# Attention on one core: the norm of the next rows and one split moved from VectorE to GpSimd, one copy from ScalarE to VectorE, one group of transposes moved ahead of a projection

## The chip, the cores and the metric

The kernel runs on one core of one Trainium2 chip. The metric is the device time of one execution in microseconds; the time before is the median of three runs, 1403.37 us (1401.46 to 1404.17).

## The reference

One layer of a language model over 64 sequences of 128 tokens, model width 256, all in float32. Cut to what matters here:

```
h = W[x] + 2.0 * (A[x] @ B)                        # rank 16
n = (h - mean) / sqrt(var + 1e-5)
q, k, v = n @ Wq.T, n @ Wk.T, n @ Wv.T              # 16 heads of 16
p = softmax(causal(q @ k.T / 4))
h = h + (p @ v) @ Wo.T
h = h + FFN(norm(h))                                # shared expert + top 4 of 16 routed experts
```

## The kernel before

The kernel has two blocks with a join of all engines between them. `attention_block` takes the first half of the time, `expert_block` the second. The change lies wholly in `attention_block`.

**Tiling.** The 64 sequences go in 32 pairs; body `i` of each engine works on pair `i`, sequences `a = 2i` and `b = 2i + 1`. The bodies are unrolled in Python. Each engine has its own list of work, in an order written out by hand; between the engines there are only semaphores. All is software-pipelined: in body `i` TensorE also makes q, k and v of pair `i+1`, and VectorE embeds pair `i+2`.

**Precision.** A matmul in full precision is done as three passes over a rounded high part and a rounded remainder, so each operand is written twice: the high part (by ScalarE, or by a cast) and the low part (source minus high part). "Splitting" is this pair of operations.

**The stages of one sequence.** TensorE makes scores (L393). VectorE adds the mask and takes the row's extreme (`mask_scores`, L534; groups 0 to 3 of four heads). ScalarE takes the exponential with its row sum (`exponents`, L724). TensorE transposes the four heads of a group into a PSUM bank, even groups into `turn_ps[0]`, odd ones into `turn_ps[1]` (`turn_probs`, L404). The bank is copied to `probs_T`, even groups by ScalarE (`copy_turned`, L731), odd ones by VectorE (L608). TensorE applies them to v (`attend`, L423). VectorE scales the result by the reciprocal of the sums (`norm_attention`, L552 and L554) and splits it (`split_attention`, L559 and L561). TensorE projects it (`project_out`, L432), and VectorE adds it to `h` (`add_attention`, L603).

**The next pair's rows.** In the second half of body `i` VectorE embeds pair `i+2` from `lora` (TensorE, L339): `embed` (L576, L581) and `average` (L588, L591). GpSimd takes the power -0.5 (`root`, L285). VectorE normalises into `xn` (`norm`, L598). At the head of body `i+1` TensorE transposes `xn` into `misc_ps` (`turn_x`, L348), ScalarE writes the high part (`high_x`, L753), VectorE the low part (`low_x`, L615), and TensorE makes k and then q (`project_k`, `project_q`, both L357), which ScalarE and VectorE split (L765, L758; L622, L630).

**Order around the change.** TensorE at the head of a body: transposes of groups 0 and 1 of `a`, half of the scores of `b`, `turn_x`, `project_out` of the sequence before, transposes of group 2, `project_k`, transposes of group 3. VectorE at the tail of a body: mask of group 2 of the next sequence, `embed`, `average`, `norm_attention(b)`, `norm(i+2)`, `split_attention(b)`, mask of group 3; the next body begins with `low_x`. ScalarE at the head: copy of the turned group 0, exponentials of group 2, `high_x`, exponentials of group 3. GpSimd per body: split of one piece of the experts' weights (L291, L293), `root(i+2)`, then the four indirect gathers of pair `i+3` (L275, L279). GpSimd's list ends with `ln_root` (L157, L159), the power for the first four sequences' second norm; ScalarE's list ends with `ln_norm` (L166), which waits for it.

Of the kernel before, what the change touches and what calls it, by code (L numbers as in the profile page):

```python
# [16 lines left out]
ALU = mybir.AluOpType  # L17
# [64 lines left out]
def need(eng, sem, count):  # L82

    if not isinstance(count, int) or count > 0:
        eng.wait_ge(sem, count)
# [85 lines left out]
def attention_block(nc, ctx, h, ffn_hi, ffn_lo, ident, ln, idx_d, emb_d, lora_a_d, lora_b_d, attn_w_d, ffn_w_d,  # L171
# [94 lines left out]
    @block.gpsimd  # L266
    def _(pool):
        def gather(pair):

            need(pool, embedded, 2 * pair)  # L270
            nc.gpsimd.tensor_copy(idx_pair[:], idx[:, bass.ds(2 * pair, 2)]).then_inc(idx_copied, 1)
            need_before(pool, idx_in, 16, (idx_copied, pair + 1))
            for s in range(2):
                at = bass.IndirectOffsetOnAxis(ap=idx_pair[:, s:s + 1], axis=0)
                nc.gpsimd.indirect_dma_start(out=a_rows[:, s, 0:RANK], out_offset=None, in_=lora_a_d,  # L275
                                             in_offset=at).then_inc(a_in, 16)
            for s in range(2):
                at = bass.IndirectOffsetOnAxis(ap=idx_pair[:, s:s + 1], axis=0)
                nc.gpsimd.indirect_dma_start(out=emb_rows[:, s, :], out_offset=None, in_=emb_d,  # L279
                                             in_offset=at).then_inc(rows_in, 16)  # L280

        def root(pair):

            pool.wait_ge(eps_added, pair + 1)
            nc.gpsimd.tensor_tensor(rstd[:], var_eps[:], minus_half[:], ALU.pow).then_inc(rstd_ready, 1)  # L285

        def split_piece(i):

            at = bass.ds(i * PIECE, PIECE)
            pool.wait_ge(piece_in, 16 * (i + 1))  # L290
            nc.gpsimd.tensor_copy(ffn_hi[:, at], piece[:]).then_inc(piece_hi, 1)  # L291
            pool.wait_ge(piece_hi, i + 1)
            nc.gpsimd.tensor_tensor(ffn_lo[:, at], piece[:], ffn_hi[:, at].bitcast(F32),  # L293
                                    ALU.subtract).then_inc(piece_lo, 1)

        nc.gpsimd.memset(xn[:, 0, :], 0.0).then_inc(zeros_set, 1)
        nc.gpsimd.memset(a_rows, 0.0).then_inc(zeros_set, 1)
        nc.gpsimd.memset(minus_half[:], -0.5).then_inc(zeros_set, 1)
        nc.gpsimd.memset(v_wide[:], 0.0).then_inc(zeros_set, 1)
        nc.gpsimd.memset(recip[:], 0.0).then_inc(zeros_set, 1)  # L300
        pool.wait_ge(zeros_set, 5)
        pool.wait_ge(idx_in, 16)
        gather(0)
        root(0)
        gather(1)
        root(1)
        gather(2)

        def body(i, roots=True, gathers=True):
            split_piece(i)  # L310
            if roots:
                root(i + 2)
            if gathers:
                gather(i + 3)

        body(0)
        for i in range(1, PAIRS - 3):
            body(i)
        body(PAIRS - 3, gathers=False)
        body(PAIRS - 2, roots=False, gathers=False)  # L320
        body(PAIRS - 1, roots=False, gathers=False)
        nc.gpsimd.memset(ln["minus_half"][:], -0.5).then_inc(ln["half_set"], 1)
        pool.wait_ge(ln["half_set"], 1)
        ln_root(nc, pool, ln, 0)

    @block.tensor
    def _(pe):
# [132 lines left out]
        def body(i, first=False, following=True, after=True):  # L460

            a, b, before = 2 * i, 2 * i + 1, 2 * i - 1
            need(pe, turn_even_out, 4 * i)
            turn_probs(a, 0)
            if following:
                pe.wait_ge(embedded, 2 * i + 4)
            else:
                pe.wait_ge(turn_odd_out, 4 * i)
            turn_probs(a, 1)
            scores(b, 1, 0)  # L470
            if following:
                turn_x(i + 1)
            if not first:
                project_out(before)
            pe.wait_ge(turn_even_out, 2 * a + 1)
            turn_probs(a, 2)
            if following:
                project_k(i + 1)
            pe.wait_ge(turn_odd_out, 2 * a + 1)
            turn_probs(a, 3)  # L480
            if first:
                pe.wait_ge(a_out, 2)
            turn_recip(a)
            scores(b, 1, 1)
            if following:
                project_q(i + 1)
            attend(a, 0)

            if following:
                pe.wait_ge(q_hi, i + 2)  # L490
                pe.wait_ge(q_lo, i + 2)
            else:
                pe.wait_ge(turn_even_out, 2 * a + 2)
            turn_probs(b, 0)
            pe.wait_ge(turn_odd_out, 2 * a + 2)
            turn_probs(b, 1)
            if following:
                qk_read(i + 1)
                scores(b + 1, 0, 0)
            if after:  # L500
                pe.wait_ge(attn_normed, a + 1)
                turn_a(i + 2)
            project_out(a)
            if following:
                project_v(i + 1)
            pe.wait_ge(turn_even_out, 2 * b + 1)
            turn_probs(b, 2)
            pe.wait_ge(turn_odd_out, 2 * b + 1)
            turn_probs(b, 3)
            if after:  # L510
                pe.wait_ge(a_out, i + 3)
            turn_recip(b)
            if following:
                scores(b + 1, 0, 1)
            if after:
                lora(i + 2)
            attend(b, 1)
# [9 lines left out]
    def _(dve):  # L527
# [21 lines left out]
        def norm_attention(n):  # L549

            dve.wait_ge(attn_done, n + 1)
            nc.vector.tensor_copy(recip_rows[:], attn_ps[:, D:2 * D]).then_inc(recip_rows_out, 1)  # L552
            dve.wait_ge(recip_rows_out, n + 1)
            nc.vector.tensor_tensor(attn[:], attn_ps[:, 0:D], recip_rows[:], ALU.mult).then_inc(attn_normed, 1)  # L554

        def split_attention(n):
# [26 lines left out]
        def average(pair):  # L583

            for s in range(2):
                n = 2 * pair + s
                dve.wait_ge(stats_done, n + 1)
                nc.vector.bn_aggr(mean_var[:, s, :], stats[:, s, :]).then_inc(mv_done, 1)  # L588
            dve.wait_ge(mv_done, 2 * pair + 2)
            need(dve, rstd_ready, pair)  # L590
            nc.vector.tensor_scalar(var_eps[:], mean_var[:, :, 1], EPS, None, ALU.add).then_inc(eps_added, 1)  # L591
# [13 lines left out]
        def copy_turned(n, g):  # L605
            dve.wait_ge(turned, 4 * n + g + 1)
            need(dve, attn_done, n)
            nc.vector.tensor_copy(probs_T[:, 4 * g:4 * g + 4, :],  # L608
                                  turn_ps[1][:].rearrange("p (j q) -> p j q", j=4)).then_inc(turn_odd_out, 1)

        def low_x(pair):
            dve.wait_ge(x_turned, pair + 1)
# [47 lines left out]
        mask_scores(0, 2)  # L660
        norm(1)
        mask_scores(0, 3)

        def body(i, first=False, following=True, after=True):
            a, b, before = 2 * i, 2 * i + 1, 2 * i - 1
            if following:
                low_x(i + 1)
            copy_turned(a, 1)
            mask_scores(b, 0)
            if not first:  # L670
                add_attention(before)
            invert_sums(a)
            mask_scores(b, 1)
            copy_turned(a, 3)
            turn_recip(a)
            mask_scores(b, 2, 3)
            if following:
                low_q(i + 1)
                low_k(i + 1)
            else:  # L680
                dve.wait_ge(added, SEQS - 2)
                ln_measure(nc, ln, 0)
                ln_average(nc, dve, ln, 0)
                ln_spread(nc, dve, ln, 0)

            norm_attention(a)
            split_attention(a)
            copy_turned(b, 1)
            if following:
                mask_scores(b + 1, 0, 1)  # L690
            if after:
                low_a(i + 2)
            add_attention(a)
            invert_sums(b)
            copy_turned(b, 3)
            turn_recip(b)
            if following:
                mask_scores(b + 1, 2)
            if after:
                embed(i + 2)  # L700
                average(i + 2)
            norm_attention(b)
            if after:
                norm(i + 2)
            split_attention(b)
            if following:
                mask_scores(b + 1, 3)

# [8 lines left out]
    def _(act):  # L717
# [65 lines left out]

        def body(i, following=True, after=True):
            a, b = 2 * i, 2 * i + 1
            copy_turned(a, 0)
            exponents(a, 2)
            if following:
                high_x(i + 1)
# [966 lines left out]
```

## Time and profile before

| quantity | value |
|---|---|
| median of 3 runs | 1403.37 us |
| the profiled execution | 1402.75 us |
| its span | 1401.0 us |
| TensorE busy | 1337.3 us (95%) |
| VectorE busy | 1081.3 us (77%) |
| ScalarE busy | 941.4 us (67%) |
| GpSimd busy | 595.1 us (42%) |

A span is the time from the first to the last record of the profiled execution. A busy share is an average over two blocks with different limits: VectorE is busy nine tenths of the time in the attention and six or seven tenths in the experts. "Issue" as releaser means that the profile saw no semaphore event that ended the idle time. TensorE appears as PE (matmuls) and PEld (weight loads, which run ahead of the matmuls and show better when the engine really waited).

### The profile page before, as it was taken

The numbers are of one execution on the slowest core, as the hardware profiler recorded it, in microseconds if no ns is written. First come the engines' busy times: TensorE is split into PE (matmuls) and PEld (weight loads), VectorE is DVE, ScalarE is ACT, GpSimd is POOL, SyncE is SP. The second block draws the span as 40 slices with busy tenths as digits, with TensorE's granted clock in tenths as the row PEclk, the third lists the DMA queues.
The fourth block names the chain that finished last, engine by engine and source line by source line (L and its number), as shares of the span: only waits on it lengthen the run. The fifth ranks groups of instructions, "written<-read, shape, count | busy, mean of one in ns | idle before, by whom it ended". The sixth has DMA issues, their size and how long they took to land.

```text
span 1401.0 us, 37326 instructions
## 1 busy us (share of the span) xinstructions
PE 1337.3 (95%) x11076; PEld 1148.8 (82%) x11076; DVE 1081.3 (77%) x4760; ACT 941.4 (67%) x3316; POOL 595.1 (42%) x690
## 2 busy tenths in 40 slices
PE   4999999999999999999799999998999999999996
PEld 4888888888888888887688888887888888888885
DVE  4899999999999999999577777778666555655563
ACT  3898889889888988898555555554545545545443
POOL 4233233223322332330145454545537876565565
PEclk9999999999999999999799999999999999999998
DMA  1010011001001100110012222222246776666664
GB/s 56 26 27 18 22 26 26 15 26 26 23 18 26 26 18 22 27 26 6 9 58 93 85 78 77 89 78 77 101 101 119 132 119 108 104 106 105 101 109 58
DMA packets 66866, 83.11 MB, mean 59 GB/s; under 512 B 10193, under 2 KB 59761, under 8 KB 66545
## 3 DMA queue, kind: packets, MB, share of 16 engines
q0 software_dynamic: 32384, 47.29, 17.8%
q1 hardware_dynamic: 34288, 33.43, 9.0%
q8 instruction: 98, 1.61, 0.5%
q14 instruction: 96, 0.78, 0.2%
HBM read 33.94 MB, written 46.74 MB: 58 GB/s over the span
## 4 chain that ended last, share of the span: by engine, by line
PE 45%; DMA 3%; DVE 2%; issue 1%; ACT 1%; POOL 0%; POOLq 0%; ACTq 0%; DVEq 0%
PE gate_ps L1213 12%; PE gate_ps L1141 6%; PE up_ps L1141 6%; PE out_ps L1237 6%; PE out_ps L1153 6%; DMA out<-silu,xs 3%; PE up_ps L1226 2%; PE misc_ps L1107 2%; PE misc_ps L1100 1%; PE misc_ps L1199 1%; PE aux_ps L1199 1%; PE aux_ps L1123 1%; POOL out L1036 0%; PE aux_ps L1114 0%; PE aux_ps L1126 0%
## 5 line engine op out<-in xcount | busy, mean ns | idle before, releaser
L724 ACT ACTIVATE probs<-probs,neg_max 128x128 f32<-128x128 f32 x1024 | 396.4, 391 | 24.0 <-DVE recip L542 17.1
L1036 POOL DMA_INDIRECT out<-silu,xs x140 | 216.4, 1546 | 137.5 <-ACT silu L1670 100.1
L534 DVE CUSTOM_DVE_ANT_0 probs<-scores_ps,mask 128x128 f32<-128x128 f32 x1024 | 228.3, 281 | 11.3 <-issue 10.3
L724 ACT ACTIVATION_READ_ACCUMULATOR probs<-probs,neg_max 128x1 f32 x1024 | 194.6, 190 | 0.0
L1213 PE MATMUL gate_ps<-ffn_hi,xT 128*128 x560 | 193.2, 405 | 0.2 <-DVE xT L1527 0.2
L285 POOL TENSOR_TENSOR rstd<-var_eps,minus_half 128x2 f32<-128x2 f32 x32 | 23.2, 725 | 386.5 <-DVE var_eps L591 386.5
L404 PE MATMUL turn_ps<-ident,probs 128*128 128x128 f32 x1024 | 149.0, 278 | 6.3 <-ACT probs L724 3.8
L404 PEld LDWEIGHTS turn_ps<-ident,probs 128*128 128x128 f32 x1024 | 113.3, 142 | 26.8 <-issue 26.4
L1670 ACT ACTIVATE silu<-out_ps 128x256 f32<-128x256 f32 x140 | 53.9, 385 | 121.1 <-DMA out<-silu,xs 107.2
L393 PE MATMUL scores_ps<-kT,qT 32*128 32x256 f32 x1536 | 124.3, 293 | 6.6 <-issue 5.6
L1213 PEld LDWEIGHTS gate_ps<-ffn_hi,xT 128*128 128x128 f32 x560 | 105.3, 188 | 21.2 <-issue 0.4
L393 PEld LDWEIGHTS scores_ps<-kT,qT 32*128 32x128 f32 x1536 | 99.4, 184 | 28.1 <-issue 23.0
L1527 DVE TENSOR_TENSOR xT<-misc_ps,xT 128x256 fp32r<-128x256 f32 x70 | 29.7, 425 | 113.0 <-ACT xT L1655 113.0
L1213 PE MATMUL gate_ps<-ffn_lo,xT 128*128 x280 | 110.9, 396 | 0.0
L731 ACT ACTIVATE probs_T<-turn_ps 128x512 f32<-128x512 f32 x128 | 75.8, 592 | 39.3 <-PE turn_ps L404 34.5
L1660 ACT ACTIVATE silu<-gate_ps 128x256 f32<-128x256 f32 x140 | 55.5, 398 | 67.2 <-PE gate_ps L1213 64.2
L608 DVE COPY probs_T<-turn_ps 128x512 f32<-128x512 f32 x128 | 87.8, 686 | 9.8 <-PE turn_ps L404 9.8
L996 POOL DMA_INDIRECT expert_rows<-later_rows,slot_int x80 | 79.3, 991 | 23.9 <-issue 18.3
L1625 ACT ACTIVATE hid_hi<-hid 128x512 fp32r<-128x512 f32 x64 | 40.4, 631 | 69.7 <-DVE hid L1396 69.5
L1141 PE MATMUL gate_ps<-xT,ffn_hi 128*128 128x512 f32 x256 | 83.1, 406 | 1.2 <-DVE xT L1274 1.2
L1237 PE MATMUL out_ps<-ffn_hi,hid_hi 128*128 x280 | 79.5, 284 | 3.4 <-DVE hid_lo L1545 3.3
L534 DVE DVE_READ_ACCUMULATOR2_ANT neg_max<- 128x1 f32 x1024 | 82.4, 80 | 0.1
(201 smaller groups left out, 3621.9 us busy)
## 6 DMA issues: line engine op xcount, KB each, us to landing
xs<-expert_rows SPq DMA_DIRECT2D x140, 132.0 KB, 2.3
out<-h SPq DMA_DIRECT2D x16, 512.0 KB, 3.1
piece<-in_ffn_w SPq DMA_DIRECT2D x32, 144.0 KB, 2.1
out<-silu,xs POOLq DMA_INDIRECT x140
expert_rows<-later_rows,slot_int POOLq DMA_INDIRECT x80, 2.4
probs<-in_attn_w SPq DMA_DIRECT2D x1, 1024.0 KB, 5.3
first_rows<-in_lora_a,idx_pair POOLq DMA_INDIRECT x64
first_rows<-in_emb,idx_pair POOLq DMA_INDIRECT x64, 2.8
```

Source lines behind the costliest of these rows:

```text
L393: mm = nc.tensor.matmul(scores_ps[g][:, c * 2 * P:(c + 1) * 2 * P].rearrange("p (e k) -> p e k", e=2), qT[r:r + 32, a, c, s * P:(s + 1) * ...
L404: mm = nc.tensor.transpose(turn_ps[g % 2][:, j * P:(j + 1) * P], probs[:, 4 * g + j, :], ident[:])
L534: last = nc.vector.tensor_tensor_reduce(probs[:, 4 * g + j, :], scores_ps[g][:, j * P:(j + 1) * P], mask[:], 1.0, NEVER, ALU.add, ALU.min, ...
L608: nc.vector.tensor_copy(probs_T[:, 4 * g:4 * g + 4, :], turn_ps[1][:].rearrange("p (j q) -> p j q", j=4)).then_inc(turn_odd_out, 1)
L724: last = nc.scalar.activation(probs[:, j, :], probs[:, j, :], ACT.Exp, bias=neg_max[:, j:j + 1], scale=-1.0, accum_out=sums[:, j:j + 1])
L731: nc.scalar.activation(probs_T[:, 4 * g:4 * g + 4, :], turn_ps[0][:].rearrange("p (j q) -> p j q", j=4), ACT.Copy).then_inc(turn_even_out, 1)
L996: nc.gpsimd.indirect_dma_start(out=rows_d, out_offset=at, in_=rows[b][:, t, :], in_offset=None).then_inc(scattered[b] if k else first_in, 16)
L1036: nc.gpsimd.indirect_dma_start(out=out_d, out_offset=at, in_=silu[:, t % 2, D:2 * D], in_offset=None, compute_op=ALU.add).then_inc(result_ ...
L1141: mm = nc.tensor.matmul(ps[:], w[a][:, k, c * P:(c + 1) * P], xT[:, parity, b, k, :], start=(k == 0 and n == 0), stop=(k == KC - 1 and n = ...
L1153: mm = nc.tensor.matmul(out_ps[t // 2][:, (t % 2) * D:(t % 2 + 1) * D], hid_r[a][:, p % 2, t * P:(t + 1) * P], down_w[b][:, CH_ROUTED + p, :],
L1213: mm = nc.tensor.matmul(gate_ps[t % 2][:].rearrange("p (w n) -> p w n", w=2), xT[:, 0, a, k, at:at + P], both_w[b][:, :, k, bass.ds(column ...
L1237: mm = nc.tensor.matmul(out_ps[t % 2][:, 0:D], mid[a][:, t % 2, c * P:(c + 1) * P], whole[b][:, bass.ds(2 * column + (DOWN_AT + c * D), D) ...
```

## The change

Four edits. `norm(i+2)` of bodies 0 to 29 goes from VectorE to GpSimd, right behind `root(i+2)`. `split_attention` of each second sequence (`b`) goes from VectorE to GpSimd, behind that norm and ahead of the gathers. The copy of the turned group 0 of each first sequence (`a`) goes from ScalarE to VectorE, to the tail of the body before. On TensorE the transposes of group 2 of `a` go ahead of `project_out`. VectorE gets two guards in existing functions: `norm_attention` waits for the split before, `average` for the norm before.

```diff
@@ gpsimd
+        def norm(pair):
+            pool.wait_ge(rstd_ready, pair + 1)
+            pool.wait_ge(x_turned, pair)
+            for s in range(2):
+                nc.gpsimd.tensor_scalar(xn[:, s, :], h[:, 2 * pair + s, :], mean_var[:, s, 0:1], rstd[:, s:s + 1],
+                                        ALU.subtract, ALU.mult).then_inc(normed, 1)
+
+        def split_attention(n):
+            pool.wait_ge(attn_normed, n + 1)
+            pool.wait_ge(out_done, n)
+            nc.gpsimd.tensor_copy(attn_r[:, 0, :], attn[:]).then_inc(attn_hi, 1)
+            pool.wait_ge(attn_hi, n + 1)
+            nc.gpsimd.tensor_tensor(attn_r[:, 1, :], attn[:], attn_r[:, 0, :].bitcast(F32),
+                                    ALU.subtract).then_inc(attn_lo, 1)
@@ gpsimd body
             split_piece(i)
             if roots:
                 root(i + 2)
+                norm(i + 2)
+            split_attention(2 * i + 1)
             if gathers:
                 gather(i + 3)
@@ tensor body
             if following:
                 turn_x(i + 1)
+            pe.wait_ge(turn_even_out, 2 * a + 1)
+            turn_probs(a, 2)
             if not first:
                 project_out(before)
-            pe.wait_ge(turn_even_out, 2 * a + 1)
-            turn_probs(a, 2)
@@ vector, norm_attention and average
+            need(dve, attn_lo, n)
             nc.vector.tensor_tensor(attn[:], attn_ps[:, 0:D], recip_rows[:], ALU.mult).then_inc(attn_normed, 1)
...
+                need(dve, normed, 2 * pair)
                 nc.vector.bn_aggr(mean_var[:, s, :], stats[:, s, :]).then_inc(mv_done, 1)
@@ vector, copy_turned
             nc.vector.tensor_copy(probs_T[:, 4 * g:4 * g + 4, :],
-                                  turn_ps[1][:].rearrange("p (j q) -> p j q", j=4)).then_inc(turn_odd_out, 1)
+                                  turn_ps[g % 2][:].rearrange("p (j q) -> p j q", j=4)
+                                  ).then_inc(turn_odd_out if g % 2 else turn_even_out, 1)
@@ vector, ahead of the bodies and in them
         mask_scores(0, 3)
+        copy_turned(0, 0)
...
             norm_attention(b)
-            if after:
-                norm(i + 2)
-            split_attention(b)
+            if following:
+                copy_turned(b + 1, 0)
             if following:
                 mask_scores(b + 1, 3)
@@ scalar body
-            copy_turned(a, 0)
             exponents(a, 2)
```

## Rows read from the trace of the kernel before

**Rows 1.** Windows: busy us of each engine in 100 us of attention.

```profile
400.00:500.00 100.00, 97.27 (x1062) 82.33 (x1060) 93.30 (x472) 89.03 (x383) 28.92 (x40) 1.00 0.09 23
```

**Rows 2.** Timeline, where one body meets the next (start us, us, engine, line).

```profile
434.37 0.97 PE L339 MATMUL turn_ps<-lora_b,a_T 128*128 128x256 f32 x6
...
437.33 0.73 POOL L285 TENSOR_TENSOR rstd<-var_eps,minus_half 128x2 f32<-128x2 f32 x1 [12.77 <-DVE var_eps L591]
...
438.10 0.73 DVE L598 TENSOR_SCALAR xn<-h,mean_var,rstd 128x256 f32<-128x256 f32 x2
...
438.89 0.43 PEld L348 LDWEIGHTS misc_ps<-ident,xn 128*128 128x128 f32 x4 [0.17 <-DVE xn L598]
...
439.07 0.43 DVE L561 TENSOR_TENSOR attn_r<-attn,attn_r 128x256 fp32r<-128x256 f32 x1
...
439.55 0.77 PEld L432 LDWEIGHTS attn_ps<-attn_w,attn_r 128*128 128x128 f32 x6 [0.24 <-DVE attn_r L561]
...
439.65 0.58 ACT L753 ACTIVATE xT<-misc_ps 128x512 fp32r<-128x512 f32 x1
...
440.26 0.08 DVE L534 DVE_READ_ACCUMULATOR2_ANT neg_max<- 128x1 f32 x1
440.32 0.69 DVE L615 TENSOR_TENSOR xT<-misc_ps,xT 128x512 fp32r<-128x512 f32 x1
...
441.13 1.49 PEld L357 LDWEIGHTS misc_ps<-xT,attn_w 128*128 128x128 f32 x12 [0.41 <-issue]
```

**Rows 3.** Timeline, the middle of a body, one period earlier.

```profile
424.01 1.70 PE L357 MATMUL turn_ps<-xT,attn_w 128*128 128x256 f32 x12
...
427.06 1.40 DVE L630 SCALAR_TENSOR_TENSOR kT<-misc_ps,parity,kT 128x512 fp32r<-128x512 f32 x2
```

**Rows 4.** Waits, 100 to 680 us (us in total, times, longest).

```profile
ACT probs L724 <- DVE recip L542: 15.0, 27, 0.9
...
DVE qT L622 <- ACT qT L758: 12.5, 28, 0.5
```

**Rows 5.** GpSimd's power in 300 to 500 us: count, duration, first and last start.

```profile
L285 POOL TENSOR_TENSOR rstd<-var_eps,minus_half x10: 718/726/732, 315.7 to 498.0; 128x2 f32<-128x2 f32 x10
```

**Rows 6.** Groups of GpSimd's instructions, whole run (shapes, count, busy us, mean ns, idle before).

```profile
L293 POOL TENSOR_TENSOR ffn_lo<-piece,ffn_hi 128x288 fp32r<-128x288 f32 x32 | 25.8, 805 | 2.7
...
L291 POOL CAST ffn_hi<-piece 128x288 fp32r<-128x288 f32 x32 | 13.8, 432 | 2.3 <-DMA piece<-in_ffn_w 2.2
...
L271 POOL COPY idx_pair<-idx 128x2 int32<-128x2 int32 x32 | 5.6, 175 | 0.4 <-DMA idx<-in_idx 0.4
...
L159 POOL TENSOR_TENSOR shift<-minus_mean,rstd 128x4 f32<-128x4 f32 x16 | 3.3, 206 | 1.3
...
L296 POOL MEMSET xn<- 128x256 f32 x1 | 0.3, 311 | 0.3 <-POOLq L1749 0.3
```

**Rows 7.** Timeline, the last norm of the attention block.

```profile
640.31 0.41 POOL L291 CAST ffn_hi<-piece 128x288 fp32r<-128x288 f32 x1
...
640.36 1.38 DVE L598 TENSOR_SCALAR xn<-h,mean_var,rstd 128x256 f32<-128x256 f32 x2
...
640.80 0.79 POOL L293 TENSOR_TENSOR ffn_lo<-piece,ffn_hi 128x288 fp32r<-128x288 f32 x1
```

**Rows 8.** Timeline, ScalarE at the head of the last body.

```profile
660.23 0.60 ACT L731 ACTIVATE probs_T<-turn_ps 128x512 f32<-128x512 f32 x1
```

**Rows 9.** Timeline, the end of attention and the first transposes of the experts.

```profile
669.75 1.01 POOL L157 TENSOR_TENSOR rstd<-var_eps,minus_half 128x4 f32<-128x4 f32 x1 [24.57 <-DVE var_eps L150]
...
673.80 2.06 ACT L166 ACTIVATE first_rows<-h,shift,rstd 128x256 f32<-128x256 f32 x4
...
677.70 0.42 DVE L554 TENSOR_TENSOR attn<-attn_ps,recip_rows 128x256 f32<-128x256 f32 x1
...
680.65 0.42 DVE L603 TENSOR_TENSOR h<-attn_ps,h 128x256 f32<-128x256 f32 x1 [1.74 <-PE attn_ps L432]
...
681.37 0.71 PEld L1100 LDWEIGHTS misc_ps<-ident,first_rows 128*128 128x128 f32 x4 [1.05 <-issue]
```

## The prediction

> **What bounds the kernel now.** I read the windows first. In the steady attention stretch [rows 1] TensorE is busy 97.3 of 100 us, VectorE 93.3, ScalarE 89.0 and GpSimd 28.9. So the change takes work from two engines that are nearly full and gives it to one that idles. That is the argument for it, and it is one of shares. Whether the shares decide, the timeline must say.
>
> The timeline where two bodies meet [rows 2] shows a chain that goes through every engine, with each link starting as the one before ends. TensorE's lora ends at 435.34; VectorE embeds, measures and thereby releases GpSimd's power, 437.33 to 438.06; VectorE's two norms run 438.10 to 438.83; TensorE turns the rows from 438.89; ScalarE writes their high part 439.65 to 440.23; VectorE the low part 440.32 to 441.01; TensorE's project_k starts at 441.13. I call this the row chain. From the norm's end to project_k it takes 2.30 us.
>
> Beside it runs VectorE's own queue: split until 439.50, four masks until 440.34, then the low part at 440.32. Both arrive together: the high part is ready at 440.23, only 0.09 us before VectorE is free. So relieving VectorE's queue here can bring at most 0.09 us, since then the row chain holds the low part.
>
> The middle of the body [rows 3] is a second chain, untouched by the change: project_q ends at 425.71, ScalarE and then VectorE split q, VectorE ends k's low part at 428.46, and TensorE needs that for the next scores. Within it VectorE waits 0.45 us for ScalarE's q (12.5 us in 28 waits) and ScalarE 0.56 us for VectorE's reciprocal (15.0 in 27) [rows 4]: both already have slack between project_k and project_q, where TensorE sets the pace. From project_k to lora the time is set by TensorE and this second chain, and nothing of it becomes shorter by the change. The period is thus closed by the row chain: it is latency, not load. Ten powers from 315.7 to 498.0 make a period of 20.26 us [rows 5]: the way once round the chains.
>
> **The change, part by part.**
>
> *The norm on GpSimd.* VectorE's version costs the row chain 0.04 us of handover and 0.73 us for both sequences [rows 2], 0.77 in all. GpSimd's price for a 128x256 operation with one input tensor and two arithmetic steps isn't in the trace. The nearest rows [rows 6]: the cast of 288 columns takes 0.432 us and the copy of 2 columns 0.175, which gives 0.90 ns a column and 0.403 us for 256. The subtraction of two tensors takes 0.805 for 288 and 0.206 for 4, so 2.11 ns a column and 0.738 for 256. A memset of 128x256, which reads nothing, takes 0.311 and is the lower end. With d for one norm, two of them take 2d less some 0.06 us of overlap (estimate; the copy L271 starts 0.01 us before the power's recorded end, and memsets overlap a little more), and GpSimd waits for its own power, for which I take the 0.08 us by which the weight piece's subtraction starts after its cast (640.72 to 640.80) [rows 7]. That is 2d + 0.02 against 0.77, or 2d - 0.75. To this come the satisfied waits added in average, on the same chain, and in norm_attention, ahead of the first sequence's split: between 0 and 0.12 us; the norm on VectorE passes two waits in 0.04 [rows 2], so I take 0.04 in all. The period grows by 2d - 0.71: by -0.09 us at the memset's price, +0.10 at the cast's, +0.77 at the two-tensor price. The instruction reads one tensor, so I put it close to the cast, d = 0.46, an allowance of 0.06 for the second step and the two per-row operands: +0.21 us. Over 30 norms that is +6.3 us, with ends of -2.7 and +23.
>
> *The split of the second sequence on GpSimd.* Behind the norm: cast 0.403, own wait 0.08, subtraction 0.738, so 1.22 us behind the norm's end, where VectorE had it 0.67 us behind. What follows on TensorE hides it, because the transposes of group 2 now stand ahead of it: turn_x's loads (0.06 + 0.43) and group 2 (0.40: what is left between 440.32, the end of the projection's loads, and 441.13 when the 0.41 of waiting is taken off) [rows 2]. So TensorE asks 0.89 us behind the norm's end and gets it at 1.27; the projection's loads (0.77) end at 2.04, and the row chain allows project_k 2.30 behind. Nothing is lost as long as the subtraction does not exceed its 0.738 by more than some 0.2. Without the reorder group 2's 0.40 would come after it and take this margin and 0.1 more; the reorder only pays for the split.
>
> *The first turned group on VectorE.* It takes about what ScalarE's copy takes, 0.60 [rows 8], say 0.7, where the norm (0.73) and the split (until 0.67 behind it) stood [rows 2]; it waits for transposes that start when norm_attention does. VectorE reaches the masks some 0.7 us earlier than before and then waits for the high part. The masks' earlier end helps group 3's exponentials, which were not late. ScalarE has 0.60 us less and waits for the turned rows instead of arriving with them. Both count as nothing in the steady part: if VectorE's cover were gone, the 0.09 us above is the whole margin.
>
> *GpSimd's queue.* The four gathers start about 2d + 1.3 us later, and the weight piece behind them too. GpSimd had idled 12.77 us before the power [rows 2], so this 2.2 us fits; the gathered rows are first turned in the second half of the next body, behind that idle time's beginning. Nothing waits. In one place GpSimd's subtraction ran together with VectorE's norm, and the two norms took 1.38 us in place of 0.73 [rows 7]; that meeting goes away, -0.6 us once. The Trainium skill, "SBUF — State Buffer", port contention: a VectorE instruction with two SBUF inputs or in a two-port mode and a GpSimd instruction exclude each other. By that rule a meeting in every body would cost up to the 0.65 us of this row each time; what now stands beside the norm and the split on VectorE (the copy from PSUM, the masks, the low part) reads one SBUF tensor at most, so the sum holds no such term.
>
> *The ends of the block.* In the last body ScalarE sets the pace and starts with the copy that goes, 0.60 us with a little overlap behind it [rows 8]: -0.5. Against this stands the handover to the experts [rows 9]. GpSimd's last power ended at 670.76 and ScalarE's ln_norm at 675.86, long before VectorE's last addition at 681.07, on which the join waited. Now ln_root is queued behind the split of sequence 63, which waits for attn at 678.12. Split: 0.08 + 0.403 + 0.08 + 0.738, to 679.42. Power 0.08 + 1.01, product 0.08 + 0.206, to 680.8. ScalarE 0.10 (estimate of the handover) + 2.06, to 682.95, join 0.30: 683.25 against 681.37, +1.9 us once. The last projection itself is only 0.5 later and lies beside this.
>
> **Sum.** 6.3 + 1.9 - 0.6 - 0.5 = +7.1 us on the profiled execution's 1402.75 (its span 1401.0 and 1.75 around it), 1409.9. The median lies 0.6 above the profiled run, so 1410.5 is forecast.
>
> **Rivals.** A measurement of this kernel tells about 0.2%, 2.8 us, from no change.
>
> *No change.* GpSimd's norm costs what its cast costs, and the added waits cost nothing: 0.806 - 0.75 = +0.06 a period, 1.7 us, plus 0.8 of the ends, on the median: 1405.9. For it: one tensor is read, like in the cast. Against: two steps and two operands more than a cast. 
>
> *Faster.* The norms run at the memset's pace, 0.311. Then project_k comes 0.09 us a period earlier, for here the relieved VectorE is free to follow: -2.7 + 0.8, 1401.5. If in addition the waits of TensorE for the rows, the split and the low part (0.17, 0.24 and 0.41 [rows 2]) all shrank to the bare 0.06 between norm and turning, 0.64 us a period, it would be 1385; for that the norm would have to end before VectorE's did. The point from which it decides: 2d under 0.71 us. For it speaks VectorE's 93%; against it, that GpSimd starts from the same power and reads what a memset does not.
>
> **How the numbers follow.** Forecast 0.48, two-tensor price 0.16, no change 0.24, faster 0.12. The range from 1401 to 1425 leaves out half of the faster case and half of the two-tensor case. Slower by over 0.2%: 0.64; within: 0.24; faster: 0.12.
>
> **What would show it.** GpSimd's tensor_scalar near 460 ns; the period from power to power near 20.5 us in place of 20.26; ScalarE's high part waiting for the turned rows in every body and VectorE's low part for ScalarE; project_k still 2.3 us behind the norm; TensorE waiting longer for xn than 0.17 us; ln_norm ending after the last addition, the experts' first transposes 1.9 us later relative to the last attn. The forecast is wrong if the period shrinks though the norm ends no earlier, or if ScalarE's or VectorE's relief moves project_q or the scores behind it.

## The result: 5% slower, and its profile

The changed kernel takes 1474.41 us (median of 4 runs, 1471.8 to 1475.34) against 1403.18 us (4 runs), a ratio of 1.0511 with a 95% interval of 1.0489 to 1.0532. I had forecast slower by 7 us, with a range up to 1425; it is slower by 71. The profiled execution has a span of 1472.8 us, 71.8 more than before.

First the windows of the changed kernel: stretch, its length, busy us and instructions of PE, PEld, DVE, ACT and POOL, granted clock, DMA share, GB/s.

```profile
100.00:600.00 500.00, 453.83 (x4718) 389.03 (x4717) 403.48 (x2048) 386.86 (x1678) 210.88 (x267) 0.95 0.08 21
```

Against [rows 1] VectorE fell from 93 to 81 busy us in 100, ScalarE from 89 to 77, and TensorE from 97 to 91. The two engines were relieved, as the change wanted, and TensorE lost work too: everybody waits. The granted clock has gone from 1.00 to 0.95.

The period, in the same view as [rows 5] (nine powers from 300.2 to 481.3: 22.64 us; before 20.26):

```profile
L285 POOL TENSOR_TENSOR rstd<-var_eps,minus_half x9: 723/732/735, 300.2 to 481.3; 128x2 f32<-128x2 f32 x9
```

Where it goes is in the timeline where two bodies meet, the stretch that answers to [rows 2]:

```profile
413.34 0.72 POOL L285 TENSOR_TENSOR rstd<-var_eps,minus_half 128x2 f32<-128x2 f32 x1 [11.52 <-DVE var_eps L610]
...
414.17 2.44 POOL L291 TENSOR_SCALAR xn<-h,mean_var,rstd 128x256 f32<-128x256 f32 x2
...
416.58 0.39 POOL L297 CAST attn_r<-attn 128x256 fp32r<-128x256 f32 x1
416.67 0.43 PEld L365 LDWEIGHTS misc_ps<-ident,xn 128*128 128x128 f32 x4 [2.16 <-POOL xn L291]
...
417.05 0.73 POOL L299 TENSOR_TENSOR attn_r<-attn,attn_r 128x256 fp32r<-128x256 f32 x1
...
417.37 0.60 ACT L773 ACTIVATE xT<-misc_ps 128x512 fp32r<-128x512 f32 x1 [2.48 <-PE misc_ps L365]
...
417.83 1.20 PEld L449 LDWEIGHTS attn_ps<-attn_w,attn_r 128*128 128x128 f32 x6 [0.30 <-POOL attn_r L299]
...
418.05 0.69 DVE L635 TENSOR_TENSOR xT<-misc_ps,xT 128x512 fp32r<-128x512 f32 x1 [2.57 <-PE misc_ps L365]
...
418.92 2.63 PEld L374 LDWEIGHTS misc_ps<-xT,attn_w 128*128 128x128 f32 x12
```

Two things are to be seen. GpSimd's two norms take 2.44 us, where VectorE's took 0.73, and TensorE, ScalarE and VectorE stand for 2.16, 2.48 and 2.57 us until they are through. And behind the wait TensorE is slow: the same six weight loads of the projection take 1.20 us instead of 0.77, the twelve of project_k 2.63 instead of 1.49.

The price is steady over the whole block (duration in ns: least, median, most):

```profile
L291 POOL TENSOR_SCALAR xn<-h,mean_var,rstd x60: 1210/1218/1232, 51.8 to 709.9; 128x256 f32<-128x256 f32 x60
```

Three bodies of this kernel in a row, each from the projection on, as windows with the granted clock in the column behind the five engines:

```profile
394.70:398.40 3.70, 3.70 (x22) 3.64 (x22) 3.41 (x20) 2.90 (x13) 2.30 (x5) 0.61 0.03 2
417.80:421.50 3.70, 3.67 (x18) 3.67 (x19) 3.41 (x20) 2.91 (x14) 2.30 (x4) 0.54 0.02 2
440.90:444.60 3.70, 3.56 (x29) 3.23 (x31) 3.42 (x21) 2.91 (x14) 2.30 (x5) 1.00 0.03 2
```

The wait ahead of the first is this one:

```profile
393.61 0.42 PEld L365 LDWEIGHTS misc_ps<-ident,xn 128*128 128x128 f32 x4 [1.94 <-POOL xn L291]
```

TensorE had waited 1.94 us ahead of the first window, 2.16 ahead of the second and 1.94 ahead of the third. In the first two it then ran near the lower of its two levels, 1.2 GHz of 2.4, and did 22 and 18 matmuls; in the third it stayed on the upper and did 29. So the length of this wait doesn't decide: it is 1.93 to 1.95 us in 28 of the 30 bodies with a moved norm, and the clock behind it fell (0.54 to 0.69 in such a window) in 19 of the 30 and stayed at 1.00 in 11. The periods fall into two kinds accordingly: 21.93 or 21.94 us in nine of the eleven where the clock stayed up (22.30 in the other two), 22.8 to 23.3 where it fell. I call the first kind undisturbed; in the kernel before it is 20.22.

**The account.** From pair 1's power to pair 31's the trace of before has 609.7 us, the changed one 678.5: 68.8 of the 71.8 us. Over the 29 periods that hold a moved norm the mean grew from 20.25 to 22.65, 2.40 each, 69.7 in all; the first period gave 0.9 back. Of the 2.40, 1.68 is what the undisturbed periods show (21.93 less 20.25, the mean of before; against its undisturbed 20.22 it is 1.71), 49 us, and 0.72 on average is the clock, 21 us. The thirtieth norm lies behind the last power: from there to the last attn it takes 40.26 us in place of 38.10, 2.2 more. The handover is 1.9 more. Against these stand 0.6 less ahead of pair 1's power and 0.4 less in the experts.

### The profile page after: what moved, and what is told of

It reads as the page before. It is cut to its first block and busy times, and to the rows that moved or that the text cites. A ratio compares the mean times of both kernels' runs of the same rounds, so it can differ in the third digit from the quotient of the medians.

```text
span 1472.8 us, 37449 instructions
## 1 busy us (share of the span) xinstructions
PE 1360.9 (92%) x11076; PEld 1178.2 (80%) x11076; DVE 1062.3 (72%) x4668; ACT 926.8 (63%) x3284; POOL 704.6 (48%) x814
## 5 line engine op out<-in xcount | busy, mean ns | idle before, releaser
L285 POOL TENSOR_TENSOR rstd<-var_eps,minus_half 128x2 f32<-128x2 f32 x32 | 23.3, 728 | 346.1 <-DVE var_eps L610 346.1
L421 PE MATMUL turn_ps<-ident,probs 128*128 128x128 f32 x1024 | 152.3, 283 | 4.9 <-ACT probs L744 2.0
L627 DVE COPY probs_T<-turn_ps 128x512 f32<-128x512 f32 x160 | 109.6, 685 | 20.7 <-PE turn_ps L421 20.6
L410 PEld LDWEIGHTS scores_ps<-kT,qT 32*128 32x128 f32 x1536 | 99.2, 183 | 28.5 <-issue 22.8
L275 POOL DMA_INDIRECT first_rows<-in_lora_a,idx_pair x64 | 67.4, 1053 | 37.0 <-POOL idx_pair L271 25.4
```

Of the source, the lines that this page charges most:

```text
L410: mm = nc.tensor.matmul(scores_ps[g][:, c * 2 * P:(c + 1) * 2 * P].rearrange("p (e k) -> p e k", e=2), qT[r:r + 32, a, c, s * P:(s + 1) * ...
L421: mm = nc.tensor.transpose(turn_ps[g % 2][:, j * P:(j + 1) * P], probs[:, 4 * g + j, :], ident[:])
L627: nc.vector.tensor_copy(probs_T[:, 4 * g:4 * g + 4, :], turn_ps[g % 2][:].rearrange("p (j q) -> p j q", j=4)).then_inc(turn_odd_out if g % ...
```

## The experiments

Each kernel ran on the same chip as its runs of before, and a ratio is to those.

**1. The norm alone.** The kernel before with only the norm moved, with its waits and the guard in `average`:

```diff
 root(i + 2)
+norm(i + 2)          # on GpSimd, as in the change
...
 norm_attention(b)
-if after:
-    norm(i + 2)      # on VectorE
 split_attention(b)
```

> The kernel before with one edit: norm(i+2) on GpSimd behind root(i+2); splits, copies and TensorE's order as before. The trace of the changed kernel shows 1.218 us for one norm on GpSimd. Theory (the norm's latency in the row chain, and TensorE's clock behind the wait it makes): the whole loss is here, 30 x (2 x 1.22 - 0.73) = 51 us and some 20 us of clock, so 1465 to 1478, periods between powers of 21.9 and 23.0 to 23.3 us. Rival (GpSimd's queue, the split behind the norm or the reorder take a good part): under 1440.

Measured: 1473.98 us, ratio 1.0486 (1.0452 to 1.0521). The groups of its trace by source line:

```profile
L285 POOL TENSOR_TENSOR rstd<-var_eps,minus_half x9: 725/733/735, 302.0 to 483.1; 128x2 f32<-128x2 f32 x9
...
L291 POOL TENSOR_SCALAR xn<-h,mean_var,rstd x60: 1210/1248/1328, 55.0 to 712.3; 128x256 f32<-128x256 f32 x60
```

The period is 22.64 us, the same as in the full change. The moved norm alone costs 69.0 us of the 71.2; what the other three edits cost beside it is no more than the handover's 1.9 and noise. Here, where VectorE's split runs beside the norm, the norm takes 1.248 in the median and up to 1.328.

**2. All but the norm.** The changed kernel with the norm back on VectorE:

```diff
 root(i + 2)
-norm(i + 2)
...
 norm_attention(b)
+if after:
+    norm(i + 2)      # on VectorE
 if following:
     copy_turned(b + 1, 0)
```

> The changed kernel with the norm back on VectorE, ahead of the copy of the turned group; the split of each second sequence stays on GpSimd, the copy on VectorE, group 2 ahead of project_out. Theory: the row chain is as before, VectorE's relief in it is worth at most 0.09 us a period, the handover costs 1.9 us once: 1401 to 1405, the period between powers 20.1 to 20.3 us. Rival (GpSimd's split or the added waits cost something in each body): over 1410. Rival (relief of ScalarE and VectorE pays): under 1398.

Measured: 1420.42 us, ratio 1.0108 (1.0085 to 1.013), 20.78 us a period: my theory missed. The timeline of this kernel shows why:

```profile
426.88 0.42 DVE L571 TENSOR_TENSOR attn<-attn_ps,recip_rows 128x256 f32<-128x256 f32 x1
...
427.37 1.36 DVE L616 TENSOR_SCALAR xn<-h,mean_var,rstd 128x256 f32<-128x256 f32 x2
427.38 0.39 POOL L297 CAST attn_r<-attn 128x256 fp32r<-128x256 f32 x1
...
427.85 0.72 POOL L299 TENSOR_TENSOR attn_r<-attn,attn_r 128x256 fp32r<-128x256 f32 x1
...
428.78 0.42 PEld L364 LDWEIGHTS misc_ps<-ident,xn 128*128 128x128 f32 x4 [0.78 <-DVE xn L616]
```

VectorE's norms and GpSimd's split both wait for attn and start together at 427.4, and the norms take 1.36 us instead of 0.73. It is the meeting of [rows 7], now in every body. The next run takes it away.

**3. The same, with the split behind the norm.**

```diff
 root(i + 2)
+pool.wait_ge(normed, 2 * i + 6)
 split_attention(2 * i + 1)
```

> The run with all but the norm, and GpSimd waits for VectorE's norm before it splits, so that the two no longer run together. Theory (the meeting of norm and split costs 0.56 a period): VectorE's norms take 0.73 again, the period falls to 20.15 to 20.25 and the time to 1401 to 1405, though the split ends 0.7 us later. Rival (something else in that run costs it, such as the later split or the added waits): the period stays over 20.6 and the time over 1413.

Measured: 1402.11 us, ratio 0.9995 (0.9978 to 1.0013).

```profile
434.64 0.73 DVE L617 TENSOR_SCALAR xn<-h,mean_var,rstd 128x256 f32<-128x256 f32 x2
435.43 0.42 PEld L365 LDWEIGHTS misc_ps<-ident,xn 128*128 128x128 f32 x4 [0.17 <-DVE xn L617]
...
435.44 0.39 POOL L297 CAST attn_r<-attn 128x256 fp32r<-128x256 f32 x1 [0.84 <-DVE xn L617]
...
435.92 0.73 POOL L299 TENSOR_TENSOR attn_r<-attn,attn_r 128x256 fp32r<-128x256 f32 x1
...
436.70 0.77 PEld L449 LDWEIGHTS attn_ps<-attn_w,attn_r 128*128 128x128 f32 x6 [0.25 <-POOL attn_r L299]
...
437.62 1.49 PEld L374 LDWEIGHTS misc_ps<-xT,attn_w 128*128 128x128 f32 x12
```

One added wait brings 18 us back between the medians, 16 when each is taken against the kernel before on its own chip, and 0.61 us a period in the traces. The norms are 0.73 again though the split starts 0.8 us later, and the period is 20.17. The split ends 1.28 us behind the norm and is in time, with project_k at 2.25 behind it. Three of the four edits are thus neutral at best, and only if the split keeps off the norm.

**4. The last power ahead of the last split**, on top of run 3:

```diff
 def body(i, roots=True, gathers=True):
     split_piece(i)
+    if i == PAIRS - 1:
+        ...                      # the memset of minus_half and its wait, moved here
+        ln_root(nc, pool, ln, 0)
...
 body(PAIRS - 1, roots=False, gathers=False)
-...
-ln_root(nc, pool, ln, 0)
```

> The kernel of the run before (split after norm), and GpSimd's last power (ln_root) is put ahead of the split of sequence 63. Theory (the handover to the experts waits for ln_root, ln_norm and the join): 1.5 to 2.2 us less than that run, 1399.5 to 1403, and the experts' first transposes about 3.7 us behind the last attn instead of 5.4. Rival (the join has other late comers): within 0.5 us of it.

Measured: 1401.14 us, ratio 0.9981 (0.9967 to 0.9994). The handover, first in the changed kernel, then here, is [rows 9] again:

```profile
748.10 0.42 DVE L572 TENSOR_TENSOR attn<-attn_ps,recip_rows 128x256 f32<-128x256 f32 x1
...
749.07 0.72 POOL L299 TENSOR_TENSOR attn_r<-attn,attn_r 128x256 fp32r<-128x256 f32 x1
...
749.91 1.03 POOL L157 TENSOR_TENSOR rstd<-var_eps,minus_half 128x4 f32<-128x4 f32 x1
...
751.26 2.07 ACT L166 ACTIVATE first_rows<-h,shift,rstd 128x256 f32<-128x256 f32 x4 [7.96 <-POOL shift L159]
...
753.62 0.71 PEld L1119 LDWEIGHTS misc_ps<-ident,first_rows 128*128 128x128 f32 x4 [2.42 <-ACT first_rows L166]
```

```profile
674.67 0.42 DVE L573 TENSOR_TENSOR attn<-attn_ps,recip_rows 128x256 f32<-128x256 f32 x1
...
678.10 0.42 DVE L623 TENSOR_TENSOR h<-attn_ps,h 128x256 f32<-128x256 f32 x1 [3.00 <-PE attn_ps L450]
...
678.82 0.71 PEld L1122 LDWEIGHTS misc_ps<-ident,first_rows 128*128 128x128 f32 x4 [1.05 <-issue]
```

From the last attn's end to the experts' first transposes: 3.25 us before, 5.10 in the changed kernel, 5.06 in run 3, 3.73 here. The handover is shown in the trace, where it gives back 1.3 us. The medians are 1.0 apart, less than the 1.5 to 2.2 expected, and the two runs overlap (1398.09 to 1402.71 against 1397.76 to 1405.08), so the times alone wouldn't show it. This version is the only one below the kernel before with its whole interval, by some 2 us.

**5. The copy and the reorder alone**: run 2 with the split back on VectorE behind the norm.

```diff
-split_attention(2 * i + 1)       # GpSimd
...
     norm(i + 2)                  # VectorE
+split_attention(b)
 if following:
     copy_turned(b + 1, 0)
```

> The run with all but the norm, and the split of each second sequence back on VectorE too: only the copy of the first turned group moves from ScalarE to VectorE, and group 2 stands ahead of project_out. The run with all but the norm took 20.78 us a period, 0.56 more than before, and its trace shows VectorE's two norms at 1.36 us in place of 0.73 while GpSimd splits. Theory (that meeting is the 0.56): here the norms are 0.73 again, but VectorE's queue carries 0.69 us more ahead of the low part and has 0.09 of slack, so 20.8 to 20.9 us a period and 1417 to 1423. Rival (the reorder or the copy itself costs the 0.56, and the queue has more slack than I read): the period stays at 20.78 although the norms are short, or falls to 20.3.

Measured: 1416.81 us, ratio 1.0093 (1.0059 to 1.0127), 20.74 us a period.

```profile
425.70 0.68 DVE L625 COPY probs_T<-turn_ps 128x512 f32<-128x512 f32 x1
425.87 0.60 ACT L774 ACTIVATE xT<-misc_ps 128x512 fp32r<-128x512 f32 x1 [0.48 <-PE misc_ps L363]
...
426.30 0.28 DVE L549 CUSTOM_DVE_ANT_0 probs<-scores_ps,mask 128x128 f32<-128x128 f32 x1
...
427.14 0.69 DVE L633 TENSOR_TENSOR xT<-misc_ps,xT 128x512 fp32r<-128x512 f32 x1
```

The time is as expected; the period lies just below the 20.8 to 20.9 of the theory and as near to the rival's 20.78. What decides between them is the trace, and run 3. The high part is ready at 426.47, but the low part starts only at 427.14, behind the copy and the masks; and run 3 has the same copy and the same reorder at 20.17, so neither costs the 0.56 by itself. The masks start 0.60 us behind the copy's start, and these 0.60 cost 0.52 (20.74 against the undisturbed 20.22), so the queue's slack was about the 0.09 that I had read. ScalarE's relief of 0.60 us a body is worth little: in the runs where its copy is gone the high part starts 0.70 us behind the turning of the rows in place of 0.77, and run 3's period is 0.05 shorter than before.

**6. The low part ahead of the masks.** The kernel before, with one order changed on VectorE:

```diff
 split_attention(b)
-if following:
+if not after and following:
     mask_scores(b + 1, 3)
...
 low_x(i + 1)
+if following and not first:
+    mask_scores(a, 3)
 copy_turned(a, 1)
```

> The kernel before with one edit: VectorE makes the low part of the turned rows ahead of the mask of group 3, so that nothing of VectorE's queue stands between the split and the low part. Theory (the row chain allows 0.09 us and no more): the period goes from 20.25 to 20.15 to 20.25, 0 to 3 us less in time, 1400 to 1404. Rival (VectorE's queue is the limit, its four masks of 0.84 us stand in the way): the period falls to under 20.0 and the time by over 8 us.

Measured: 1435.16 us, ratio 1.0233 (1.0208 to 1.0259), 21.27 us a period. Both theories missed.

```profile
434.00 0.74 DVE L598 TENSOR_SCALAR xn<-h,mean_var,rstd 128x256 f32<-128x256 f32 x2
...
434.97 0.43 DVE L561 TENSOR_TENSOR attn_r<-attn,attn_r 128x256 fp32r<-128x256 f32 x1
...
435.57 0.58 ACT L755 ACTIVATE xT<-misc_ps 128x512 fp32r<-128x512 f32 x1
...
436.23 0.69 DVE L615 TENSOR_TENSOR xT<-misc_ps,xT 128x512 fp32r<-128x512 f32 x1 [0.83 <-ACT xT L755]
...
437.04 1.49 PEld L357 LDWEIGHTS misc_ps<-xT,attn_w 128*128 128x128 f32 x12 [0.41 <-issue]
...
437.80 0.40 ACT L726 ACTIVATE probs<-probs,neg_max 128x128 f32<-128x128 f32 x1 [1.66 <-DVE neg_max L534]
```

VectorE idles 0.83 us for the high part, about the time that the masks had filled: the row chain does hold the low part, as I had read. Even so the low part starts 0.08 us behind the high part's end, and project_k 2.30 us behind the norm's, as before: the 0.09 us that I had allowed as the most that relief could bring were a handover, and relief of VectorE brings nothing here. What I had not asked is who waits for the masks. ScalarE's exponentials of group 3 now start 1.66 us late, and TensorE's transposes, the reciprocal and the rest follow. The slack of a chain isn't the slack of what stands beside it.

**7. What makes GpSimd's operation dear.** The changed kernel, two operations in the norm's place:

```diff
-for s in range(2):
-    nc.gpsimd.tensor_scalar(xn[:, s, :], h[:, 2 * pair + s, :], mean_var[:, s, 0:1], rstd[:, s:s + 1], ALU.subtract, ALU.mult)
+nc.gpsimd.tensor_scalar(xn[:, 0, :], h[:, 2 * pair, :], 0.125, 2.0, ALU.subtract, ALU.mult)
+nc.gpsimd.tensor_scalar(xn[:, 1, :], h[:, 2 * pair + 1, :], rstd[:, 1:2], None, ALU.mult)
```

> The changed kernel, but GpSimd's norm is left out and replaced by two operations of the same size: for the first sequence (h - 0.125) * 2.0 with two constants, for the second h * rstd with one per-row operand and one step; everything behind it is computed from these values. It prices the operand forms. Theory A (the per-row operands make the 1.218 us): the first takes 0.4 to 0.5 us, the second about 0.8. Theory B (two arithmetic steps make it): the first about 1.2, the second 0.6 to 0.8. In both the period follows the sum S of the two: 20.26 + S - 0.73 as long as the clock stays up, 1.1 more where it falls.

Measured: 1460.63 us, ratio 1.0397 (1.0364 to 1.0429).

```profile
L290 POOL TENSOR_SCALAR xn<-h x30: 1099/1102/1104, 51.8 to 692.5; 128x256 f32<-128x256 f32 x30
...
L292 POOL TENSOR_SCALAR xn<-h,rstd x30: 924/924/925, 52.9 to 693.6; 128x256 f32<-128x256 f32 x30
```

Two steps with constants 1.102 us, one step with a per-row operand 0.924, two steps with two per-row operands 1.218. Theory A falls, since constants don't make it cheap, and B holds only in part: the second step is worth 0.2 to 0.3 us at most. Most of the price is in every form tried. What the engine does in it stays open, and so does how much of it is fixed and how much goes with the columns, since all forms had 256.

**8. The chain at about the price I had assumed.** The changed kernel, a copy in the norm's place; it leaves the normalisation out:

```diff
-    nc.gpsimd.tensor_scalar(xn[:, s, :], h[:, 2 * pair + s, :], mean_var[:, s, 0:1], rstd[:, s:s + 1], ALU.subtract, ALU.mult)
+    nc.gpsimd.tensor_copy(xn[:, s, :], h[:, 2 * pair + s, :])
```

> The changed kernel, but GpSimd's norm is left out and a copy of the same 256 columns stands in its place, so everything behind it is computed from rows that are not normalised. It gives the chain the price that my forecast started from. Theory (the chain's law was right and only the price of the operation was wrong): a copy takes about 0.40 us, the two 0.80 in place of 0.73 on VectorE plus 0.04 more of handover, the period is 20.25 to 20.4 us, TensorE's clock does not fall, and the time is 1403 to 1409. Rival (the split on GpSimd, the added waits or a meeting of GpSimd with VectorE have a price of their own in the whole change): over 1412 and a period over 20.6.

Measured: 1404.21 us, ratio 0.9993 (0.9977 to 1.0009).

```profile
435.06 0.73 POOL L285 TENSOR_TENSOR rstd<-var_eps,minus_half 128x2 f32<-128x2 f32 x1 [10.46 <-DVE var_eps L609]
...
435.86 0.73 POOL L291 COPY xn<-h 128x256 f32<-128x256 f32 x2
...
436.65 0.42 PEld L364 LDWEIGHTS misc_ps<-ident,xn 128*128 128x128 f32 x4 [0.20 <-POOL xn L291]
```

The copies take 0.39 us each, TensorE waits 0.20 us, the clock doesn't fall, and the undisturbed period is 20.19. So with a cheap operation the whole change is a draw. Runs 7 and 8 and the changed kernel give the law: summed durations of the two operations of 0.78, 2.03 and 2.44 us make undisturbed periods of 20.19, 21.51 and 21.93. Slope from first to last 1.05: the latency of the norm goes into the period one for one.

**9. Work in the hole.** The changed kernel with dummy transposes where TensorE waits:

```diff
 scores(b, 1, 0)
 if following:
+    need(pe, v_out, i + 1)
+    for _ in range(18):
+        nc.tensor.transpose(misc_ps[:, 0:P], ident[:], ident[:])
     turn_x(i + 1)
```

> The changed kernel with 18 extra transposes of ident into misc_ps ahead of turn_x, about 1.9 us of TensorE work inside the 2.2 us in which it waits for GpSimd's norm; results unchanged. Theory (the wait lowers the clock, and project_out and project_k then run at half speed): the clock stays up, all periods become 21.9 us, and the time falls by 17 to 22 us to 1452 to 1457. Rival (the difference between the 21.9 and the 23 us periods is something else, or the clock falls anyway): 1472 to 1480.

Measured: 1460.74 us, ratio 1.0394 (1.0372 to 1.0417). Windows of the attention, and its project_k in the groups of the same stretch:

```profile
100.00:600.00 500.00, 488.65 (x5241) 422.81 (x5239) 412.03 (x2109) 395.24 (x1719) 215.85 (x273) 1.00 0.09 22
```

```profile
L374 PEld LDWEIGHTS misc_ps<-xT,attn_w 128*128 128x128 f32 x276 | 34.3, 188 | 9.4 <-issue 9.4
```

More work, less time: the granted clock is 1.00 instead of 0.95, a load 188 ns in the mean instead of 260, and most periods lie at 22.10. That the wait lowers the clock and that this costs time is shown. The size fell short of the expected 17 to 22 us: 13.7 us came between the medians, 15.5 when each is taken against the kernel before on its own chip (71.2 less 55.8). The 18 transposes outlast the hole and lengthen a body by 0.17 us (22.10 instead of 21.93), 5 us in all. With those the clock's share comes to some 20 us, which fits the 21 of the account.

## Why the prediction was wrong, point by point

- **The bound of the kernel: right.** The row chain closes the period and is latency, not load. Run 8 and the slope of 1.05 show it. Relief of VectorE's queue brought nothing, where I had allowed up to 0.09 us a period (run 6), and ScalarE's at most 0.05, where I had put nothing.
- **The price of the norm on GpSimd: the step that failed.** I put d at 0.46 us, between the cast's 0.403 and the two-tensor subtraction's 0.738, and took the latter for the upper end. It is 1.218. The sum's law 2d - 0.71 with this d gives +1.73 a period; 1.68 was measured. The term +6.3 us should have been +50. Both ends were rows of other operations, and an operation that the trace doesn't hold need not lie between them. The row that should have warned me stood in [rows 2]: GpSimd's power of two columns takes 0.73. I read it as a peculiarity of the power and gave the whole dear case 0.16.
- **TensorE's clock: a term that was missing.** No step of the sum said what TensorE does behind a wait of 2 us. With d near 0.46 there is none (run 8 with d = 0.39: wait 0.20, no fall), so the omission did not matter at that price, but a dearer norm needed it: some 20 us, shown by run 9.
- **The waits added for order: right that they are cheap**, 0.04 taken, nothing visible in run 8.
- **The split on GpSimd: price and margin right.** 0.39, 0.08 and 0.73 us against 0.403, 0.08 and 0.738. That no term for a meeting with VectorE was needed holds in the changed kernel only because the norm itself was gone from VectorE; run 2 shows what the meeting costs, 0.63 us on the norms and, against run 3, 0.61 on the period, close to the 0.65 named.
- **The copy on VectorE: right as a null beside the two parts that left**; alone it costs 0.52 a period (run 5), its 0.60 us less the slack of some 0.09.
- **The handover: right.** +1.9 us forecast, 5.10 less 3.25 = 1.85 measured, by the path named.
- **The rivals.** The direction was the forecast's, the size beyond even the two-tensor rival's 1427.

## What to carry to other kernels

Before an operation is moved into a chain of latency, its price on the new engine must be measured in its exact form (operation, operand kinds, size); rows of other forms on that engine are not its bounds. Relief of an engine counts only if that engine is what the chain waits for, and a wait of some 2 us put before TensorE is to be priced twice, once as time and once as the clock behind it. When work goes to GpSimd, look at what VectorE does at that moment, and a wait that keeps the two apart can be worth more than the overlap.

## What the runs showed of the hardware

- GpSimd's tensor_scalar on 128x256 in float32 takes 0.92 to 1.22 us according to its form, its copy 0.39, its subtraction of two tensors 0.73. VectorE's tensor_scalar takes 0.41. The Trainium skill, "GPSIMD Engine Reference", section 3.1, puts bodies of at most two operations at 1.03 cycles per element; the 0.39 us a norm estimated from such a rate in the prediction is what the copy takes, and the norm takes 1.218. The page's section 4.1 sends elementwise work to VectorE, which agrees (0.41 us against 1.22), and calls operations with one input roughly line-rate on GpSimd, which these forms of tensor_scalar don't bear out.
- VectorE's tensor_scalar with one tensor input and two per-row operands is slowed by GpSimd's split: 1.36 us for two in place of 0.73 when they start together, 0.73 again when GpSimd is held back, while the split's own 0.39 and 0.72 us stay as they are (runs 2 and 3). The Trainium skill, "SBUF — State Buffer", section "Who interferes with whom", describes an exclusion of the two engines for VectorE instructions with two SBUF inputs or in a two-port mode; these runs agree with it if the norm is in such a mode, which no run here shows.
- TensorE's granted clock was 0.61 over 3.7 us behind one wait of 1.94 us and 1.00 behind another of 1.94 us two bodies later in the same run, and 1.00 also behind one of 2.11; with the hole filled it was 1.00 over the 500 us window of run 9. Why one of these equal waits lowers it and the other doesn't is open.
